# Transposed feed-forward products with stationary weights, fp32 down product for the shared expert, and a new order of tiles and routing

## The diff under test

Tiles of the shared expert and the first eight gathered tiles now take the weights as the stationary side (24 products of 128 columns in place of six of 512, for gate and for up), so that the hidden values come out turned. For the shared tiles they stay whole in fp32 and the down product is four fp32 matmuls with an fp32 copy of the weights, which is loaded straight into place; the eight own tiles still split them, without a DMA transpose. The order is ten shared tiles, 39 gathered ones, six shared ones. The routing steps are written out between the multiplications of the shared tiles, the gate products of the last batch come from a transpose on TensorE, hot_lane is made by two large instructions, and the mask penalty moves from GpSimd to ScalarE and one more matmul. Six weight chunks in place of four are split during the attention. At the end ScalarE weighs the read results and VectorE adds them for pairs of tiles.

```diff
+SHARED_DOWN = 2
+SEQ = [c for c in range(3 * (E + 1)) if c != SHARED_DOWN]
+CHUNKS = len(SEQ)
+ATTN_CHUNKS = {b: b - 1 for b in range(1, 7)}
+POOL_CHUNKS = 6
+STAGE_OF = [k % 2 for k in range(6)] + [4 + k for k in range(6)] + [k % 4 for k in range(14)]
+EXTRA_END = 12
+LATE_WEIGHTS = SEQ.index(21)
+FRONT = 10
+ORDER = [("s", s) for s in range(FRONT)] + [("e", i) for i in range(ET)] + [("s", s) for s in range(FRONT, T)]
 FT = len(ORDER)
 SLOT_OF = {tile: n for n, tile in enumerate(ORDER)}
 FIRST, LAST = SLOT_OF["e", 0], SLOT_OF["e", ET - 1]
...
+MOVED = FIRST + E
+SPLITS = {6: (6,), 7: (7,), 8: (8,), 9: (9, 10)}
+SPLITS.update({n: (2 * n - 9, 2 * n - 8) for n in range(10, 17)})
+SPLITS.update({17: (25,)})
+DOWNS = {n: (n - 3,) for n in range(3, 9)}
+DOWNS.update({9: (6, 7), 10: (8, 9)})
+DOWNS.update({n: (n - 2,) for n in range(FIRST + 2, MOVED + 2)})
+DOWNS.update({n: (n - 3,) for n in range(MOVED + 3, LAST)})
+DOWNS.update({LAST: (LAST - 3, LAST - 2, LAST - 1, LAST)})
+DOWNS.update({n: (n - 1,) for n in range(LAST + 2, FT)})
...
-        h = slot[5]
+        h = [slot[5], sb("h1", [P, I])[:, :]]
         h_parts = [slot[6 + i].bitcast(F16) for i in range(2)]
...
+        h_whole = h + [turned_in[1], turned_in[2], turned_in[0]]
+        x7_t = two(slot[6])
+        down_32 = [w_parts[:, j // 2, SHARED_DOWN * CH + j % 2 * 2 * D:SHARED_DOWN * CH + (j % 2 + 1) * 2 * D].bitcast(F32)
+                   for j in range(IC)]
...
+            sp.wait_ge(inv_done, 1)
+            load_chunk(14)
+            load_chunk(15)
+            for i in range(4):
+                transpose_rows(i)
...
+            for n in range(FIRST, LAST):
+                if expert_of(n) + 4 < ET:
                     transpose_rows(expert_of(n) + 4)
-                transpose_h(n)
-                if n == 2:
-                    load_chunk(10)
-                if n == 3:
-                    load_chunk(11)
-                if n == FIRST - 2:
-                    transpose_rows(0)
-                    transpose_rows(1)
-                    sp.wait_ge(inv_done, 1)
-                    load_chunk(12)
-                    load_chunk(13)
-                if n == FIRST - 1:
-                    transpose_rows(2)
-                    transpose_rows(3)
+                if turned(n):
+                    transpose_h(n)
                 for k in SPLITS.get(n, ()):
                     if next_in(k) is not None:
                         load_chunk(next_in(k))
...
+            for k in range(4):
+                sp.wait_ge(y_sent[k], 16 * ((ET - k + 3) // 4))
+            sp.wait_ge(d_done, LAST + 1)
+            for i in range(T // 2):
+                sp.dma_start(yb[i].rearrange("p t k d -> p t (k d)"), yb_v[i]).then_inc(y_loaded[i], 16)
+            for i in range(T // 2):
+                sp.wait_ge(out_ready, i + 1)
+                sp.dma_start(out.rearrange("(h t p) d -> h p t d", t=2, p=P)[i], x1[:, 2 * i:2 * i + 2, :]).then_inc(out_stored, 16)
+            sp.wait_ge(out_stored, 16 * (T // 2))
...
+                pool.wait_ge(sm_loaded[q], 8 * (b - q) + 16)
                 alone(pool, pool_passed)
-                pool.tensor_scalar(cm[q], cm[q], 0.0, MASKED, ALU.is_le, ALU.mult).then_inc(pen_ready, 1)
-                pool.wait_ge(pen_ready, b + 1)
-                pool.tensor_tensor(log_m[q], log_m[q], cm[q], ALU.add).then_inc(pen_added, 1)
-                pool.wait_ge(sm_loaded[q], 8 * (b - q) + 16)
-                pool.wait_ge(pen_added, b + 1)
                 pool.tensor_tensor(log_m[q], log_m[q],
...
+                at_least(act, s_done, b - 1)
+                act.activation(barred[q], cm[q], ACT.Relu, bias=one[:, :], scale=-(2.0 ** 126)).then_inc(pen_ready, 1)
...
             def h_out(n):
+                if n == LAST:
+                    act.wait_ge(turn_done, 1)
+                    act.activation(own_h(n, 0), bank[2 * (n % 3)][:, :], ACT.Copy).then_inc(hhi_ready, 1)
+                    return
                 act.wait_ge(h_ready, n + 1)
-                if n >= 2:
-                    act.wait_ge(ht_made[(n - 2) % 3], 16 * ((n - 2) // 3 + 1))
-                act.activation(h_parts[n % 2][:, 0:I], h, ACT.Copy).then_inc(hhi_ready, 1)
-            def y_out(i):
-                r, n = i % 4, SLOT_OF["e", i]
+                if turned(n):
+                    if turned(n - 2):
+                        act.wait_ge(ht_made[(n - 2) % 3], 16 * ((n - 2 - MOVED) // 3 + 1))
+                    to = h_parts[n % 2][:, 0:I]
+                else:
+                    act.wait_ge(d_done, n - 2)
+                    to = own_h(n, 0)
+                act.activation(to, h[n % 2], ACT.Copy).then_inc(hhi_ready, 1)
+            def y_out(n):
                 act.wait_ge(d_done, n + 1)
-                at_least(act, y_sent[r], 4 * (i - r))
-                act.activation(y[r], down_out(n), ACT.Copy, scale=1.0 / (SH * SW)).then_inc(y_ready, 1)
-            def results(n):
-                for m in DOWNS.get(n, ()):
-                    if kind(m) == "e":
-                        y_out(expert_of(m))
+                if n < FIRST:
+                    to, scale = ys[n], 1.0 / SH
+                else:
+                    i = expert_of(n)
+                    at_least(act, y_sent[i % 4], 4 * (i - i % 4))
+                    to, scale = y[i % 4], 1.0 / (SH * SW)
+                act.activation(to, down_out(n), ACT.Copy, scale=scale).then_inc(y_ready, 1)
...
+            def weigh(i):
+                act.wait_ge(y_loaded[i], 16)
+                act.wait_ge(w_ready, 1)
+                for t in range(2):
+                    for k, w in enumerate((w1, w2)):
+                        a = act.activation(yb[i][:, t, k, :], yb[i][:, t, k, :], ACT.Copy, scale=w[:, 2 * i + t:2 * i + t + 1])
+                a.then_inc(y_weighed, 1)
...
                 dve.wait_ge(u_done, n + 1)
                 dve.wait_ge(act_ready, n + 1)
-                at_least(dve, hlo_ready, n)
-                dve.scalar_tensor_tensor(h, bank[2 * (n % 3) + 1][:, :], SH / (SX * SW), g_act[n % 2], ALU.mult, ALU.mult
+                if kind(n) == "s":
+                    to = h_whole[n % 5]
+                    at_least(dve, d_done, n - 4 if n < FIRST else max(n - 1, LAST + 1))
+                    if n == 4:
+                        dve.wait_ge(xlo_ready, B)
+                else:
+                    to = h[n % 2]
+                    if n < FIRST + 2:
+                        dve.wait_ge(d_done, n - 4)
+                    else:
+                        dve.wait_ge(hlo_ready, n - FIRST - 1)
+                dve.scalar_tensor_tensor(to, bank[2 * (n % 3) + 1][:, :], SH / (SX * SW), g_act[n % 2], ALU.mult, ALU.mult
                                          ).then_inc(h_ready, 1)
             def h_low(n):
-                dve.wait_ge(hhi_ready, n + 1)
+                dve.wait_ge(hhi_ready, n - FIRST + 1)
                 dve.wait_ge(h_ready, n + 1)
-                dve.tensor_tensor(h_parts[n % 2][:, I:2 * I], h, h_parts[n % 2][:, 0:I], ALU.subtract).then_inc(hlo_ready, 1)
-            def y_shared(s, n):
+                whole = bank[2 * (n % 3)][:, :] if n == LAST else h[n % 2]
+                hi, lo = (h_parts[n % 2][:, 0:I], h_parts[n % 2][:, I:2 * I]) if turned(n) else (own_h(n, 0), own_h(n, 1))
+                dve.tensor_tensor(lo, whole, hi, ALU.subtract).then_inc(hlo_ready, 1)
...
+            def add_pair(i):
+                dve.wait_ge(y_weighed, i + 1)
+                dve.wait_ge(ys_added, 2 * i + 2)
+                dve.tensor_tensor(yb[i][:, :, 0, :], yb[i][:, :, 0, :], yb[i][:, :, 1, :], ALU.add).then_inc(pair_summed, 1)
+                dve.wait_ge(pair_summed, i + 1)
+                dve.tensor_tensor(x1[:, 2 * i:2 * i + 2, :], x1[:, 2 * i:2 * i + 2, :], yb[i][:, :, 0, :], ALU.add
+                                  ).then_inc(out_ready, 1)
...
-                dve.tensor_tensor(hot_tile[:, :, :], over_slots(tile_i[:, :], TOP_K * T), over_lanes(pos_hi[:, :], ET),
+                then(dve.tensor_tensor(hot_tile[:, :, :], over_slots(tile_i[:, :], TOP_K * T), over_lanes(pos_hi[:, :], ET),
+                                       ALU.is_equal))
+                dve.tensor_tensor(hot_tile[:, :, :], hot_tile[:, :, :], over_lanes(code[:, :, :].rearrange("p k t -> p (k t)"), ET),
+                                  ALU.mult).then_inc(hot_ready, 1)
+            def hot_lanes(half):
+                js = slice(half * T, (half + 1) * T)
+                dve.wait_ge(rows_stored[half], 16 * B // 2)
+                dve.wait_ge(rows_stored[1 - half], 16 * B // 2)
+                dve.tensor_tensor(hot_lane[:, js, :], over_slots(lane[:, :], T), over_lanes(pos_lo[:, js], P),
                                   ALU.is_equal).then_inc(hot_ready, 1)
-            def hot_lanes(some):
-                flat_code = code[:, :, :].rearrange("p k t -> p (k t)")
-                for j in some:
```

(180 more changed lines are left out.)

181 lines of the change are left out of this document (61 added, 120 removed).

## The program it belongs to

```python
x = x + attention(layernorm(x), ctx, ctx, cell_mask, seq_mask, W_k, b_k, W_o, b_o)
xn = layernorm(x); xf = xn.reshape(-1, 256)
probs = softmax((xn * ln_scale + ln_bias) @ gate_w.T)      # inside the ffn, 8 experts
tk_probs, tk_idx = top_k(probs, 2)                          # renormalised to w[:, e]
out = swiglu(xf, sWg, sWu, sWd)                             # silu(x @ Wg) * (x @ Wu) @ Wd, inner size 512
for e in range(8):
    out = out + w[:, e:e+1] * swiglu(xf, Wg[e], Wu[e], Wd[e])
x = x + out
```

## The kernel as it stood

| what | before |
|---|---|
| time, median of 3 runs | 359.15 us (358.93 to 359.77) |
| profiled execution | 355.53 us, of which the span is 353.8 us |
| TensorE matmuls busy | 294.7 us (83%) |
| VectorE / ScalarE / GpSimd busy | 213.6 / 148.5 / 139.8 us |
| TensorE busy, 110 to 150 us | 24.96 of 40 us, granted clock 0.83 |
| TensorE busy, 200 to 300 us | 96.6 of 100 us, granted clock 1.00 |
| TensorE busy, 330 to 354 us | 7.7 of 24 us |
| VectorE, 32 instructions that make hot_lane | 304 ns each in the median, 125.9 to 132.8 us |
| TensorE waiting for turned hidden values (DMA wk<-work) | 12.4 us in two waits |
| DMA busy share, 110 to 150 us and 150 to 200 us | 0.34 and 1.08 |

### Profiler output for the unedited kernel

How to read it: one execution, slowest core, us unless ns; L and a number is a source line. 1 busy time by engine, 2 the same in 40 slices (tenths; PEclk the granted TensorE clock), 3 DMA queues, 4 the chain that set the end, 5 groups by cost and what they waited for, 6 DMA issues and landing times.

```text
span 353.8 us, 5845 instructions
## 1 busy us (share of the span) xinstructions
PE 294.7 (83%) x1757; PEld 189.2 (53%) x1757; DVE 213.6 (60%) x481; ACT 148.5 (42%) x290; POOL 139.8 (40%) x137
## 2 busy tenths in 40 slices
PE   3889689889879809597899999999899999999803
PEld 2668478775345506263456555555466556556501
DVE  2678989997548796398886533324233333333497
ACT  2457175835532702363886434324334343443200
POOL 4689469763000002520244564536345465233000
PEclk9999989998989976899999999999999999999975
DMA  7874369882787311799999879858898897944697
GB/s 230 284 260 136 74 178 262 237 270 67 199 195 112 60 30 41 215 269 191 351 205 314 176 177 162 176 136 159 159 135 203 154 179 179 165 89 107 183 380 253
DMA packets 112812, 65.03 MB, mean 184 GB/s; under 512 B 90688, under 2 KB 104784, under 8 KB 112784
## 3 DMA queue, kind: packets, MB, share of 16 engines
q1 hardware_dynamic: 109040, 54.44, 64.3%
q0 software_dynamic: 3744, 10.23, 11.5%
HBM read 33.57 MB, written 9.45 MB: 122 GB/s over the span
## 4 chain that ended last, share of the span: by engine, by line
PE 50%; DVE 21%; DMA 12%; issue 8%; ACT 5%; SPq 3%; POOL 0%; DVEq 0%; ACTq 0%
PE bank L1143 44%; PE bank L1065 6%; DMA xf<-work 3%; DMA wo<-work 3%; DVE x L1005 2%; DVE hot_lane L963 2%; DMA work<-xrows,g_idx 2%; DVE r L767 2%; DMA x<-in_x_dram 1%; DMA wk<-work 1%; DVE work L693 1%; DMA w_parts<-ybuf 1%; DVE xf L756 1%; DMA work<-work 1%; DVE work L842 1%
## 5 line engine op out<-in xcount | busy, mean ns | idle before, releaser
L1143 PE MATMUL bank<-w_parts,work 128*128 (+1 forms) x468 | 108.8, 383 | 6.1 <-DMA work<-work 4.2
L628 ACT ACTIVATE work<-work 128x512 f16<-128x512 f32 x55 | 34.6, 629 | 106.9 <-DVE work L842 40.7
L1143 PEld LDWEIGHTS bank<-w_parts,work 128*128 128x128 f16 x468 | 46.0, 98 | 55.0 <-issue 4.9
L848 DVE TENSOR_TENSOR work<-work 128x512 f16<-128x512 f32 x55 | 38.0, 690 | 61.9 <-ACT work L628 61.8
L519 POOL DMA_INDIRECT ybuf<-work,s_idx x39 | 40.8, 1046 | 86.8 <-ACT work L635 85.6
L513 POOL DMA_INDIRECT work<-xrows,g_idx x39 | 40.3, 1034 | 73.5 <-DVE s_idx L981 53.4
L1143 PE MATMUL bank<-w_parts,xt 128*128 128x512 f16 x192 | 47.6, 400 | 0.7 <-ACT work L622 0.7
L1143 PE MATMUL bank<-w_parts,wk 128*128 (+1 forms) x228 | 29.7, 283 | 13.4 <-DMA wk<-work 12.4
L842 DVE SCALAR_TENSOR_TENSOR work<-bank,work 128x512 f32<-128x512 f32 x28 | 19.3, 689 | 28.6 <-PE bank L1143 26.5
L1143 PEld LDWEIGHTS bank<-w_parts,wk 128*128 128x128 f16 x228 | 22.6, 101 | 20.8 <-DMA wk<-work 12.8
L1065 PE MATMUL bank<-work 128*128 128x256 f32 x128 | 29.8, 382 | 4.1 <-DVE x L717 1.6
(11 more groups left out here) (158 smaller groups left out, 359.1 us busy)
## 6 DMA issues: line engine op xcount, KB each, us to landing
stage<-in_experts_dram SPq DMA_DIRECT2D x11, 512.0 KB, 5.6
w_parts<-in_experts_dram SPq DMA_DIRECT2D x10, 512.0 KB, 5.2
w_parts<-ybuf SPq DMA_DIRECT2D x8, 512.0 KB, 7.0
hot_lane<-in_experts_dram SPq DMA_DIRECT2D x6, 512.0 KB, 5.3
work<-in_ctx_dk_dram SPq DMA_DIRECT2D x8, 256.0 KB, 3.3
work<-in_cell_mask_dram SPq DMA_DIRECT2D x8, 256.0 KB, 3.6
work<-in_x_dq_dram SPq DMA_DIRECT2D x8, 256.0 KB, 3.9
x<-in_x_dram SPq DMA_DIRECT2D x8, 256.0 KB, 4.6
```

What stands on the lines that cost most here:

```text
L628: act.activation(h_parts[n % 2][:, 0:I], h, ACT.Copy).then_inc(hhi_ready, 1)
L848: dve.tensor_tensor(h_parts[n % 2][:, I:2 * I], h, h_parts[n % 2][:, 0:I], ALU.subtract).then_inc(hlo_ready, 1)
L1143: i = pe.matmul(dst, a, w[:, part, :], start=(j == 0 and m == 0), stop=(j == n - 1 and m == 2))
```

## Expected

The prediction took the routing chain to set the pace until about 150 us and TensorE to bound the kernel after; 16 plus 3 minus 5 plus 14 plus 4 is 32 us off 359.15, so 327 us, 80% between 316 and 340.

## On the chip

New time over old: 0.9227, so faster.

| what | before | after |
|---|---|---|
| time, median | 359.04 us (4 runs, 357.22 to 359.77) | 331.25 us (4 runs, 330.81 to 340.59) |
| ratio | | 0.9227, 95% interval 0.9192 to 0.9263 |
| profiled execution and its span | 355.53 and 353.8 us | 340.59 and 338.8 us; second trace 332.71 and 330.9 us |
| TensorE busy / VectorE / ScalarE / GpSimd (second trace) | 294.7 / 213.6 / 148.5 / 139.8 us | 298.6 / 185.7 / 162.1 / 117.3 us |
| matmul records | 1,757 | 2,577 |

The kernel became 27.8 us faster. Executions differ: on record the changed kernel took 330.81 to 331.34 us four times and 340.59 and 342.64 us in two slower ones, which the ratio leaves out.

What follows compares the result with a forecast made beforehand.

Steps and rivals of the forecast that it cites:

- 16 in front: Before the first gathered tile: routing chain shortens, so that tile starts at about 130 us, 16 us sooner.
- 3 for cheaper fp32 down products: Down products: four fp32 matmuls take 0.86 us against 1.3 us, saving some 3 us.
- 5 for waits in the own tiles: Eight own tiles in a row, with weights arriving for each: 5 us added for waits.
- 14 in the tail: After TensorE's end: six shared tiles hide reading and half the weighing, leaving 10 us, not 24, so 14 us less.
- 4 for down products spread better: Down products no longer pile up in front: some 4 us more saved.
- 180 us from there to the end of TensorE's work: From the first gathered tile at about 130 us, 45 gate/up pairs and 47 downs remain; TensorE ends at about 310 us.
- 128-column matmuls keep pace: Gate and up with stationary weights: loading 128 columns looks hideable, so a tile's pair keeps 2.60 us.
- The other way that the prediction named: 24 tiles: 98 ns weight loads make 48 matmuls 4.7 us, not 2.6; 50 us more, near 377 us; chance of slower 0.04.
- ten us were expected behind TensorE: Tail: with six shared tiles hiding reading and half the weighing, 10 us remain after TensorE ends.
- The 24 us it was set against: Tail of the kernel before: 24 us assumed after TensorE's end at about 330 us.

## Looking back

### Why the prediction was right, and where it was not

The prediction forecast 327 us, with 316 to 340 us as its range, and 331.25 us was measured. Its direction and its two main grounds held, idle time in front of the first gathered tile and behind TensorE's last product, but most terms of its sum were off, and that the sum came out so near is partly luck. It took off 32 us: 16 in front, 3 for cheaper fp32 down products, less 5 for waits in the own tiles, 14 in the tail, and 4 for down products spread better. In the traces the front gave 14.1 us and the tail 9.5 us, the stretch between them cost 3.5 us, and the attention, which was not in the sum, gave 2.9 us: 22.9 us. The medians differ by 27.8 us, 4.9 us more, as the traced execution of the kernel before (355.53 us) is 3.5 us below its median and that of the changed kernel (332.71 us) 1.5 us above; in which stretch these lie, no trace shows.

**The main cause.** TensorE's idle time in front of the first gathered tile and behind its last product went away. Between the last attention product and the first gathered tile TensorE was busy 43.3 of 62.1 us before and 46.0 of 48.0 us after; behind its unbroken work 18.8 us were left before and 9.3 us after. The first is shown by the routing: with the routing steps put back to their old places in the changed kernel, and hot_lane (the table by which the row list of each tile is found) made by 32 instructions again, that stretch grows by 12.6 us, TensorE waits 8.9 us for hot_lane and the kernel takes 342.3 us. The second is shown by the read of the results: held back until the last shared tile, with weighing and adding behind it, it leaves 21.8 us behind TensorE's work, and the kernel takes 345.5 us.

**The front: right in size, its grounds mixed.** The prediction put the first gathered tile at about 130 us, 16 us sooner; it starts at 128.9 us, 17.0 us sooner in the traces, 2.9 of which are a shorter attention. It named the freed VectorE, earlier gate products and fewer hot_lane instructions side by side, as if each gave a share. Apart they are worth little: the earlier routing with two hot_lane instructions, put alone into the kernel before, shortens the stretch by 5.6 us, everything else without it by 1.5 us, both together by 14.1 us. With the routing late, TensorE waits for hot_lane; with it early but shared tiles still split and turned, it waits too (7.8 us). Of the routing's share, making hot_lane went from 7.2 us (32 instructions) to 4.5 us (two); the earlier places and the earlier gate products were not measured apart.

**The fp32 down product: the step that failed.** The prediction said that four fp32 down matmuls take 0.86 us, less than the 1.31 us of twelve fp16 ones, and saved 3 us with it. Four take 1.78 us. The profile lists each fp32 matmul as two records, and the "x4" it had been read from was the end of a row of eight that the window had cut. The whole row was in the trace of the kernel before, with the next row starting at 85.50 us, so that four matmuls take 1.74 us:

```profile
83.76 1.91 PE L1065 MATMUL bank<-work 128*128 128x256 f32 x8
```

In that trace the attention's 128 fp32 matmuls have 256 such records. The Trainium skill, in "FP8 and Floating Point Precision", section "TensorE Precision Notes", says that true fp32 takes four passes through the array; the trace agrees, 1.78 us over 4 is 446 ns for 256 columns, against 109 ns for an fp16 matmul of as many. With twelve fp16 matmuls of the old shape in its place (on other numbers, so that the down product itself is left out) it fell to 1.31 us, and the stretch in front of the first gathered tile from 48.0 to 45.9 us. So this part cost time on TensorE where a gain was forecast; what it spares is the splitting, off TensorE.

**The stretch behind the first gathered tile.** The prediction had 180 us from there to the end of TensorE's work, with 5 us for waits in the eight gathered tiles that have an expert of their own, and counted 4 us more for down products that would no longer pile up in front. It took 192.7 us, 3.5 us more than before; two traces of the changed kernel differ by 2.4 us there. The eight fp32 down products in it are 7.4 us dearer than assumed (8 times 0.92), the own tiles leave TensorE idle for 6.3 us, and the 4 us for down products rested on no row and did not show. The two longest gaps, 2.04 us before the eighth own tile and 2.37 us before the tile behind it, have no releaser in the profile, but they follow late weights: VectorE ends the split of the eighth expert's gate weights at 162.28 us, and its tile starts at 162.38; the last chunk's split, for which the next tile waits, ends at 167.76 us, and that tile starts at 168.97. What fills the last 1.2 us is open, and no run changed the loading of weights.

**Stationary weights.** That 128-column matmuls keep pace was right: 48 of them take 2.68 us, 56 ns each, although each weight load is listed with 98 ns; loads overlap matmuls. The other way that the prediction named, each matmul held to its 98 ns of weight load and 377 us in all, did not come about.

**The tail: right in what hides, wrong in the difference.** With the read of the results and half of the weighing under six shared tiles, ten us were expected behind TensorE, and 9.3 us came. The 24 us it was set against were counted from 330 us, but TensorE's unbroken work had gone on to 334.98 us, so the tail gave 9.5 us and not 14.

**The attention: left out.** The prediction counted no change there. In the traces it is 2.9 us shorter, but its length varies between executions by more than that, as the last section shows, so the 2.9 us are not shown to come from the change. Two parts of the change touch it: mask work left GpSimd (put back alone, the kernel takes 342.9 us, all of the loss in the attention), and two more weight chunks are split there, which was not measured by itself.

### What to carry to other kernels

Ask of each part of a large change whether its work lies in a stretch where TensorE waits, and of two parts that aim at the same wait whether either ends it alone: here 5.6 and 1.5 us apart were 14.1 us together. Keep work that needs nothing from a late read for the time in which that read is under way. Before a duration is taken from a merged row, match its count of records with the matmuls of the program.

### What was not expected of the hardware

Small VectorE instructions, on 2 to 4 numbers in a partition, can last until the GpSimd instruction beside them ends. From the trace of the changed kernel with the mask work put back on GpSimd, VectorE's timeline:

```profile
34.41 0.46 DVE L820 SCALAR_TENSOR_TENSOR rstd<-r 128x4 f32<-128x4 f32 x1
...
53.58 2.08 DVE L816 TENSOR_TENSOR r<-r 128x4 f32<-128x4 f32 x1
...
80.21 1.11 DVE L816 TENSOR_TENSOR r<-r 128x2 f32<-128x2 f32 x1
81.35 2.05 DVE L818 SCALAR_TENSOR_TENSOR r<-r,ve 128x2 f32<-128x2 f32 x1
```

and GpSimd's timeline of the same stretches:

```profile
34.25 1.93 POOL L484 TENSOR_SCALAR work<-work 128x512 f32<-128x512 f32 x1
...
52.99 2.65 POOL L477 TENSOR_TENSOR w_parts<-stage,w_parts 128x1024 f16<-128x1024 f32 x1
...
79.51 1.79 POOL L469 TENSOR_TENSOR x<-x,bo 128x512 f32<-128x512 f32 x1
81.26 2.12 POOL L477 TENSOR_TENSOR w_parts<-stage,w_parts 128x1024 f16<-128x1024 f32 x1
```

Beside GpSimd's TENSOR_TENSOR the ends meet within 0.02 us: 55.66 and 55.64, 81.32 and 81.30, 83.40 and 83.38. Beside its TENSOR_SCALAR they do not: the instruction at 34.41 us takes 0.46 us, and GpSimd goes on for 1.3 us. The Trainium skill, in "SBUF — State Buffer", section "Who interferes with whom", says that a VectorE instruction with two SBUF inputs contends with a GpSimd instruction that reads SBUF, and calls their shared pair of ports an exclusive lock. The three pairs beside TENSOR_TENSOR agree with it. At 34 us VectorE's instruction, with two SBUF inputs as well, ended 1.3 us before GpSimd's, so not every such instruction holds it up to its end; there the measurement decides.

These instructions make the row scales that the masked scores wait for, and they lie on the chain that ended last: the root's three steps and the addition ahead of them are 12.5 of its 60 us between 30 and 90 us, and no GpSimd instruction is on it. In the changed kernel's second trace they are 0.6 of 50 us between 30 and 80 us. There GpSimd is busy 34.2 us between 10 us and the last attention product, not 58.8 us, and the seven squares of the root between 20 and 78 us take 160 to 164 ns.

The attention's length also differs between executions with the same attention: its last product starts between 78.08 and 86.63 us in the five traces that have the mask off GpSimd. The difference is there early. In the three that are ahead (78.08, 79.27 and 80.87 us) the first masked scores start at 14.99 to 15.07 us, and one small instruction ahead of them is held up, for 1.2 us. In the other two (84.42 and 86.63 us) they start at 19.00 and 19.30 us: four GpSimd additions in a row fall on the steps of the root, and one of those steps lasts 4.10 us in the one trace, while four small instructions last 1.2 to 1.4 us each in the other. Why they meet in one execution and not in another, no run shows.
